# Order of the load and the store of x in each cycle of the sync engine

## What was changed

In each cycle the sync engine's waits for the pair before (`one_in_flight`) come first, then the load is issued, then come the wait for VectorE's additions and the store. Before, the wait for the additions came first, then the waits for the pair before, the store and the load. At the end, where nothing is left to load, the order is the waits for the pair before and then the store with its wait.

```diff
-            def store(k, loads=True, earlier=True):
+            def store(k):
 
                 sp.wait_ge(y_added, Y_START + y_no(k + 1, 1))
                 sp.sem_inc(sp_paced, 1)
-                if earlier:
-
-                    sp.wait_ge(y_stored, 16 * k + START)
-                    sp.sem_inc(sp_paced, 1)
-                    sp.wait_ge(x_loaded, 16 * k + START if loads else START + 16 * (CHUNKS - AHEAD))
-                    sp.sem_inc(sp_paced, 1)
                 sp.dma_start(out_chunks[k // GROUPS, :, :, bass.ds(k % GROUPS * CHUNK, CHUNK)],
                              x_ring[:, :, bass.ds((k % RING) * CHUNK, CHUNK)]).then_inc(y_stored, 16)
+
+            def one_in_flight(k, loads):
+
+                sp.wait_ge(y_stored, 16 * k + START)
+                sp.sem_inc(sp_paced, 1)
+                sp.wait_ge(x_loaded, 16 * k + START if loads else START + 16 * (CHUNKS - AHEAD))
+                sp.sem_inc(sp_paced, 1)
...
                 if plain or g > 0:
                     loads = plain or g - 1 < CHUNKS - AHEAD
-                    store(g - 1, loads, plain or g > 1)
+                    if plain or g > 1:
+                        one_in_flight(g - 1, loads)
                     if loads:
                         load_ahead(g - 1)
+                    store(g - 1)
...
-            store(CHUNKS - 1, loads=False)
+            one_in_flight(CHUNKS - 1, False)
+            store(CHUNKS - 1)
```

## The computation

```python
def layer(x):
    v = gn(x)                                            # 32 groups, eps 1e-5
    f = relu(einsum('nchw,oc->nohw', v, W_conv) + b_conv)
    g = relu(v.mean((2, 3)) @ W_conv.T + b_conv)
    kern1 = (g * wk + bk) * wck + bck                    # 5x5 taps
    kern2 = (g * wk2 + bk2) * wck2 + bck2                # 3x3 taps, dilation 2
    o1, o2 = dw_conv(f, kern1), dw_conv(f, kern2)
    y1, y2 = W_fuse @ o1 + b_fuse, W_fuse @ o2 + b_fuse
    return x + concat(y1, y2)
```

## Baseline

| what | value |
|---|---|
| time, median of 3 runs | 1965.56 us (1965.55 to 1965.62) |
| profiled execution: time, span | 1969.91 us, 1968.1 us |
| granted TensorE clock | 0.984 of full speed |
| TensorE matmuls busy | 1772.9 us (90%), 19630 instructions |
| VectorE, ScalarE, GpSimd busy | 1358.3, 1269.1, 1477.3 us |
| DMA engines busy with packets | 90% |
| moved, mean rate | 514.49 MB, 261 GB/s |
| sync engine waits for GpSimd's `fp` | 1002.1 us, 223 times |
| sync engine waits for an earlier load (line 308) | 59.1 us, 110 times |
| sync engine waits for the additions to x (line 302) | 16.5 us, 10 times |
| sync engine waits for an earlier store (line 306) | 2.2 us, once |

### Profiler output for the unedited kernel

How to read it: one execution, slowest core, us unless ns; L and a number is a source line. 1 busy time by engine, 2 the same in 40 slices (tenths; PEclk the granted TensorE clock), 3 DMA queues, 4 the chain that set the end, 5 groups by cost and what they waited for, 6 DMA issues and landing times.

```text
span 1968.1 us, 56953 instructions
## 1 busy us (share of the span) xinstructions
PE 1772.9 (90%) x19630; PEld 1549.0 (79%) x19630; DVE 1358.3 (69%) x2200; ACT 1269.1 (64%) x2179; POOL 1477.3 (75%) x1485
## 2 busy tenths in 40 slices
PE   1889999999999999999999999999999999999997
PEld 1777788787788877887877887887887877888886
DVE  7567677766677666676676676666777666777654
ACT  1656666666666666666666666666666666666673
POOL 5777777777777777777777877777777778777783
PEclk9999999999999999999999999999999999999999
DMA  7689999999989899899999999989999899999866
GB/s 243 167 232 267 267 270 279 276 260 266 267 260 300 257 263 271 260 263 290 269 270 264 263 270 283 265 260 268 264 290 265 261 270 263 262 299 266 262 186 195
DMA packets 646003, 514.49 MB, mean 261 GB/s; under 512 B 416224, under 2 KB 645856, under 8 KB 645984
## 3 DMA queue, kind: packets, MB, share of 16 engines
q1 hardware_dynamic: 645984, 514.25, 90.0%
HBM read 205.92 MB, written 205.52 MB: 209 GB/s over the span
## 4 chain that ended last, share of the span: by engine, by line
DMA 35%; PE 19%; POOL 16%; SPq 10%; issue 10%; ACT 5%; DVE 3%; POOLq 1%; ACTq 1%; DVEq 0%
DMA x_ring<-in_x_dram 34%; POOL x_lo L373 7%; POOL fp L380 6%; SPq L296 4%; PE y_banks L793 4%; SPq L309 3%; ACT x_hi L505 3%; PE y_banks L794 3%; PE y_banks L795 3%; POOL wn L410 2%; PE even_bank L848 2%; ACT fp L526 2%; DVE o_lo L720 2%; PE even_bank L849 2%; PE even_bank L850 2%
## 5 line engine op out<-in xcount | busy, mean ns | idle before, releaser
L373 POOL TENSOR_TENSOR x_lo<-x_ring,x_hi 128x448 fp32r<-128x448 f32 x896 | 928.9, 1067 | 315.8 <-ACT x_hi L505 315.6
L730 DVE SCALAR_TENSOR_TENSOR x_ring<-y_banks,bfuse,x_ring 128x896 f32 (+3 forms) x512 | 521.4, 1029 | 247.6 <-PE y_banks L795 245.2
L610 DVE BATCH_NORM_STATS2 stats<-x_ring 128x6 f32 (+1 forms) x896 | 512.7, 613 | 2.0 <-DMA x_ring<-in_x_dram 2.0
L380 POOL TENSOR_TENSOR fp<-f_pair,fp 128x896 f16<-128x896 f32 x224 | 425.8, 1901 | 92.2 <-ACT fp L526 92.2
L793 PE MATMUL y_banks<-o_hi,wfuse_hi 128*128 128x448 f32 x898 | 365.5, 407 | 87.7 <-DVE o_lo L720 85.1
L505 ACT ACTIVATE x_hi<-x_ring 128x448 fp32r (+1 forms) x896 | 444.1, 568 | 0.0
L848 PE MATMUL even_bank<-band_hi,ft 128*128 128x96 f16 (+3 forms) x3136 | 412.4, 204 | 34.9 <-DMA ft<-fp 34.9
L849 PE MATMUL even_bank<-band_lo,ft 128*128 128x96 f16 (+3 forms) x3136 | 409.9, 203 | 0.0
L850 PE MATMUL even_bank<-band_hi,ft 128*128 128x96 f16 (+3 forms) x3136 | 407.9, 202 | 0.0
L529 ACT ACTIVATE o_hi<-even_bank,o_scale 128x448 fp32r<-128x448 f32 x224 | 141.8, 633 | 411.7 <-PE even_bank L850 407.5
L848 PEld LDWEIGHTS even_bank<-band_hi,ft 128*128 128x128 f16 x3136 | 301.0, 99 | 131.5 <-issue 84.1
(11 more groups left out here) (106 smaller groups left out, 2723.8 us busy)
## 6 DMA issues: line engine op xcount, KB each, us to landing
x_ring<-in_x_dram SPq DMA_DIRECT2D x224, 896.0 KB, 6.4
out_dram<-x_ring SPq DMA_DIRECT2D x224, 896.0 KB, 4.7
ft<-fp SPq DMA_TRANSPOSE x224, 4.0
wconv_raw<-in_L_conv_W_conv_dram SPq DMA_DIRECT2D x1, 256.0 KB
wfuse_raw<-in_L_conv_W_fuse_dram SPq DMA_DIRECT2D x1, 128.0 KB
bfuse<-in_L_conv_b_fuse_dram SPq DMA_DIRECT2D x2, 0.5 KB
taps_row<-in_L_conv_wck_dram SPq DMA_DIRECT2D x2, 0.0 KB
taps_row<-in_L_conv_bck_dram SPq DMA_DIRECT2D x2, 0.0 KB
```

Of the source, the lines that this page charges most:

```text
L373: pool.tensor_tensor(x_lo[:, s, t, 0:CHUNK], x_ring[:, t, bass.ds(at, CHUNK)], x_hi[:, s, t, 0:CHUNK].bitcast(F32), ALU.subtract).then_inc ...
L380: pool.tensor_tensor(fp[:, 1, :], f_all, fp[:, 0, :], ALU.subtract).then_inc(fl_ready, 1)
L610: ins = nc.vector.bn_stats(stats[:, t, bass.ds(BN * k, BN)], x_ring[:, t, bass.ds(at, CHUNK)])
L730: ins = nc.vector.scalar_tensor_tensor(xs, y_halves[:, h, :, lo:hi], bfuse[:, h:h + 1], xs, ALU.add, ALU.add)
```

## A guess before measuring

No engine was taken as saturated; late loads of x caused part of TensorE's idle time. With about half of TensorE's 85.1 us wait lost again, 1965.6 - 41 = 1925 us, range 1880 to 1972.

## Measured

The edit cost 1.4% of the run time.

The changed kernel takes 1993.03 us (median of 4, 1991.52 to 1994.03) beside 1965.55 us for the kernel before: ratio 1.0141, 95% interval 1.0124 to 1.0159. It is slower by 27.5 us. The span of the profiled execution is 1992.3 us. The granted TensorE clock was 0.997 of full speed, before it was 0.984, so the clock is not what makes the changed kernel slower.

What follows compares the result with a forecast made beforehand.

Steps and rivals of the forecast that it cites:

- the pair as a whole ends no earlier: Sync engine's store and load: swapping them leaves the pair's end unchanged, 7.73 us from load to load; only the phase gains.
- The load lands about 2.5 us earlier: Load of x: begins about 0.78 us earlier and takes about 4.7 us instead of 6.4, if queue place slows it.
- The earlier landing shortens VectorE's and TensorE's waits: Odd-band subtraction: gain exceeds mean waits of 1.65 us (VectorE) and 1.23 us (TensorE); about 41 us off the time.
- The strongest way to the other side: Store's tail runs into next transpose and pair: 0.4 us in 110 cycles, 44 us, time 2010 us; slower had 0.15.
- The wait for the additions matters little: Sync engine's wait for VectorE's additions before the store: 16.5 us in all, taken to matter little.

## Review

### Why the prediction was wrong

**The main cause.** With the load in front the pair of DMAs, one load and one store, takes longer: 7.98 instead of 7.22 us from its first issue to its last landing, and the sync engine may not begin the next pair before it is over. In the changed kernel nearly every turn is paced by that, and the chain of waits runs through five stores in each image. Five cycles, each from the first issue of a pair to that of the next, take 42.70 us instead of 39.34. The rest of an image runs from there over the landing of that pair's load to the first issue with the next image's weights; it became shorter by 2.44 us, 1.54 us by the earlier landing and 0.90 us in the stretch behind it. The net is 0.92 us for each image, 28.5 us in 31 images; the kernel became slower by 27.5 us. With the two issues merely swapped, and the wait for the additions where it had been, it became slower by 49.7 us.

**The step that failed: "the pair as a whole ends no earlier", so that only the phase would gain.** The forecast took the length of the pair to be the same in either order and kept 7.73 us from load to load. But the order sets the length. In the second microsecond of a pair the DMA engines moved 353 GB/s with the store in front and 116 with the load in front (one pair of each trace; the medians of all pairs are 367 and 85). The 64th of a pair's 1024 packets starts 0.79 us later than before, the 1000th 0.60 us later, and the last packets up to the landing add 0.16 us (0.98 instead of 0.82). A load alone starts as slowly, with its 64th packet 1.91 to 2.02 us behind the issue, where the kernel's last store, alone too, has it at 1.23 us; so the slow start is the load's own, and a store in front of it covers it. With half of the store put ahead of the load the 64th packet started at 1.21 us, and the pair fell to 7.75 us with a store still at its end. What in the first packets of a load takes the time, no run shows.

The Trainium skill ("DMA: Bandwidth & Descriptors", section "Anatomy of one DMA — SWDGE (gpsimd) path") puts most of a DMA's fixed cost into the receipt of its last write, heaviest for HBM, for DMAs that GpSimd issues. That would speak for the store at the end of the pair as the cause; here, with DMAs issued by the sync engine, the trace does not bear it out: from the end of the pair's last packet to its landing it is 0.41 us with the store at the end and 0.46 us with the load at the end (medians).

**The load lands about 2.5 us earlier.** The direction was right, the size was not: 1.63 us in the median. A load in front takes 5.6 us from its issue and not the 4.7 us of a store in front; the two are not alike.

**The earlier landing shortens VectorE's and TensorE's waits.** The forecast took about 41 us off for this. It did not come. VectorE waited 329.3 us for loads in 211 steps instead of 217.9 us in 132, and TensorE 107.5 instead of 85.1 us for the tile behind it. A load that lands early in its cycle does not help a step that comes round faster than the cycles do: what counted was the rate of the turns. The sync engine's 1002 us of waiting for GpSimd looked like room for a longer turn, but about 857 us of it passed while a pair was in flight. With the store in front and only the turn lengthened, by 0.34 and 0.69 us, the kernel took 2004.65 and 2074.02 us. In the second of these the five cycles are about as long as in the changed kernel (42.90 against 42.70 us) and the time is 81 us higher: once in each image the load lands 1.60 us later, and the stretch behind it is 0.87 us longer. So the earlier landing is worth something at such a cycle, but less than its price, the 3.36 us by which the five cycles grew. How much of the 81 us the lower granted clock took (0.970 against 0.997) was not measured, nor why the stretch is shorter. In the kernel before, at its shorter cycle, the variance of the next image never waited for this load.

**The strongest way to the other side.** A longer pair was named, with 0.4 us in 110 cycles (2010 us in all), and this is the way it went, with 0.76 us a pair. Its reason, a store's tail that runs into the transpose, is not what sets the orders apart: with the transposing DMA cut to one block of 14 in both orders the pairs were still 0.76 us apart (7.74 and 6.98 us).

**The wait for the additions matters little.** This was wrong too, in the change's favour. With that wait put back ahead of the load, so that load and store only changed places, the kernel took 2015.0 us, 22 us more than the changed kernel. The pair was 0.09 us longer there (8.07 us), with the two issues 0.78 instead of 0.94 us apart, and the cycle 0.11 us; why two issues that stand closer together make a longer pair was not settled.

### What to carry to other kernels

Where one transfer at a time, or one pair, is let through by a wait, the length of the whole turn sets the rate, and the order within the turn can change that length with the same bytes; estimate a swap by the end of the pair and not by the landing that gets earlier. Count how often each enters the loop that sets the time: here a later end of the turn came in five cycles of an image, an earlier landing once. And ask of a long wait what else is under way during it: a wait that passes while the engine's own transfer is in flight is no room for a longer turn, and a loop that the trace shows after a change need not have been closed before it.

### What the runs showed of the hardware

- A load and a store of 896 KB, which take turns in one queue, are not alike. In the kernel before, loads one at a time at the start landed 4.8 to 4.9 us after their issue, and the last store of the kernel, alone, 3.85 us after it. The difference is there by the 64th packet already (1.91 to 2.02 against 1.23 us after the issue). In pairs, store first is over in 7.22 us and load first in 7.98.
- A transposing DMA issued in the middle of a pair lands behind the pair. In the changed kernel it is issued 4.41 us into a pair of 7.98 and lands 1.64 us behind its end; with 1 block of 14, 2.98 us into a pair of 7.74 and 0.23 us behind its end (medians). So its time to landing tells above all when it was issued: 4.0 us before the change and 5.1 after it, and with 1 block 4.9 us with the load in front and 2.2 with the store in front, where it is issued 5.65 us into a pair of 6.98. The Trainium skill ("DMA: Bandwidth & Descriptors", section "Queues, rings and completion order") says that on each DMA engine the descriptors of a queue are consumed in the order of its ring; these landings agree.
- An instruction of the sync engine that counts a semaphore up took 0.057 us; twelve of them in each turn made the kernel 108.6 us slower.
